# Row chunks of every fourth line, and transposed scores by four heads in 128 rows

## What was changed

The lines of a row chunk are now every fourth line of the image (those with the same remainder by 4) instead of 14 neighbouring ones. The scratch for values has the layout of the chunks, so a partition is stored in one run of 1792 B and the second convolution reads it in such runs. Channels of queries and keys keep the order of the weights, so a head's 8 channels are neighbouring rows. The operands of the transposed scores hold four heads in 128 rows (q high, q low, q high, q low against k high, k high, k low, k low): two matmuls of 4 heads, each with the high and low products in one, take the place of two matmuls of 8 heads. These operands are staged by more and smaller copies: eight for `q4` and eight for `k4` in each unit. GpSimd issues all of `fill_q`, the `k4` copies and five of eight heads of `fill_k`; SyncE the rest. One of the four buffers of exp results moves.

```diff
         def ordered(dst, src, n, at, less=None):
             def view(t):
-                return t[0:n, at:at + C].rearrange("p (d s) -> p d s", d=KD)
-            a = src[0:n, 0:C].rearrange("p (s d) -> p d s", d=KD)
+                return t[0:n, at:at + C]
+            a = src[0:n, 0:C]
...
-        k_hi2 = [sb(f"k_hi2{w}", [128, UW], BF16) for w in range(2)]
-        k_lo2 = [sb(f"k_lo2{w}", [128, UW], BF16) for w in range(2)]
+        k4 = [sb(f"k4{w}", [128, 2, UW], BF16) for w in range(2)]
-        q_hilo = [sb(f"q_hilo{w}", [128, UW], BF16) for w in range(2)]
+        q4 = [sb(f"q4{w}", [128, 2, UW], BF16) for w in range(2)]
...
             if rows:
-                return dram.rearrange("b (g l) q c -> (b g) q l c", l=LINES)[4 * i.at + v]
+                return dram.rearrange("b (l g) q c -> b g q l c", l=LINES)[i.at, v]
...
-        K_SP, K_POOL = range(0, 4), range(4, NH)
-        Q_SP, Q_POOL = range(0, 4), range(4, NH)
+        K_SP, K_POOL = range(0, 3), range(3, NH)
...
+        def every_fourth(t, first, e):
+            return bass.AP(tensor=t[:, :, :].tensor, offset=(2 * first + e) * UW, ap=[[8 * UW, 32], [1, UW]])
         def fill_k(eng, i, w, heads, s_in):
...
             for s in heads:
-                eng.dma_start(head_rows(kx[w], KX_ROW[w], s, KD, s * UW), head_rows(qk_hi[w], UW, C + s, KD, 0)).then_inc(s_in[w], 16)
+                eng.dma_start(kx[w][KD * s:KD * s + KD, s, :], qk_hi[w][C + KD * s:C + KD * s + KD, :]).then_inc(s_in[w], 16)
-        def fill_q(eng, i, w, heads, s_in):
-            wait(eng, hq_in[w], unit_count(i, 32))
+        def fill_q(eng, i, w):
+            wait(eng, q4_in[w], unit_count(i, 128))
             wait(eng, st_done, cnt(i, 2 * w + 1, 7, 7 - 28))
-            for s in heads:
-                eng.dma_start(head_rows(qx[w], QX_ROW[w], s, 2 * KD, s * UW),
-                              head_rows(q_hilo[w], UW, s, 2 * KD, 0)).then_inc(s_in[w], 16)
+            for s in range(NH):
+                rows = slice(32 * (s % 4), 32 * (s % 4) + 32)
+                eng.dma_start(qx[w][rows, s, :], q4[w][rows, s // 4, :]).then_inc(qx_in_sw[w], 16)
+        def fill_k4(eng, i, w, e):
+            wait(eng, qk_low, cnt(i, 2 * w + 1, 2, 2))
+            wait(eng, st_done, cnt(i, 2 * w + 1, 7, 7 - 28))
+            rows = slice(C + 32 * e, C + 32 * e + 32)
+            for y, part in enumerate((qk_hi[w], qk_hi[w], qk_lo[w], qk_lo[w])):
+                eng.dma_start(every_fourth(k4[w], y, e), part[rows, :]).then_inc(k4_in_sw[w], 16)
...
             def store_v(i, v):
...
                 for r in range(2):
-                    sp.dma_start(dst[:, PAIRS * r:PAIRS * r + PAIRS, :],
-                                 vf[u][64 * r:64 * r + L, :].rearrange("p (j c) -> p j c", c=C)).then_inc(v_io[u], 16)
+                    sp.dma_start(v_d[i.at, v, r], vf[u][64 * r:64 * r + L, :]).then_inc(v_io[u], 16)
...
             def queries(i, w):
...
-                sp.dma_start(q_hilo[w][0:C, :], qk_hi[w][0:C, :]).then_inc(hq_in[w], 16)
-                sp.dma_start(q_hilo[w][C:2 * C, :], qk_lo[w][0:C, :]).then_inc(hq_in[w], 16)
-            def keys_twice(i, w):
...
-                for y in range(2):
-                    sp.dma_start(k_hi2[w][C * y:C * y + C, :], qk_hi[w][C:2 * C, :]).then_inc(k2_in[w], 16)
-                    sp.dma_start(k_lo2[w][C * y:C * y + C, :], qk_lo[w][C:2 * C, :]).then_inc(k2_in[w], 16)
+                for e in range(2):
+                    for y, part in enumerate((qk_hi[w], qk_lo[w], qk_hi[w], qk_lo[w])):
+                        sp.dma_start(every_fourth(q4[w], y, e), part[32 * e:32 * e + 32, :]).then_inc(q4_in[w], 16)
...
         # GpSimd
             def body(i, v):
...
-                n2 = chunk(i, v, 2)
+                n2, n3 = chunk(i, v, 2), chunk(i, v, 3)
                 if v % 2 == 0 and is_there(*n2):
-                    fill_q(pool, n2[0], 1 - w, Q_POOL, qx_in_sw)
-                if v % 2 == 0 and is_there(*n4):
-                    fill_k(pool, n4[0], w, K_POOL, kx_in_sw)
+                    fill_q(pool, n2[0], 1 - w)
+                    fill_k4(pool, n2[0], 1 - w, 0)
+                if v % 2 and is_there(*n1):
+                    fill_k4(pool, n1[0], 1 - w, 1)
+                if v % 2 and is_there(*n3):
+                    fill_k(pool, n3[0], w, K_POOL, kx_in_sw)
...
         # TensorE, scores_t
-                for n, k in enumerate((k_hi2[w], k_lo2[w])):
+                for e in range(2):
+                    four = slice(4 * e, 4 * e + 4)
                     for r in range(2):
                         ln = line_of(v, r, j)
-                        ins = pe.matmul(out[64 * r:64 * r + L].rearrange("p (s q) -> p s q", q=L),
-                                        k[:, L * ln:L * ln + L], q[:, :, ln, :], start=False, stop=n == 1)
+                        ins = pe.matmul(out[64 * r:64 * r + L].rearrange("p (s q) -> p s q", q=L)[:, four, :],
+                                        k4[w][:, e, L * ln:L * ln + L], q[:, four, ln, :], start=False, stop=e == 1)
...
         # second convolution
+            return src_d[q, (r + 2) % RB].rearrange("a w t -> w a t")[26 * s:26 * s + 30]
...
-    v_d = scratch("v_scratch", [B, H, W, C], F32)
+    v_d = scratch("v_scratch", [B, RB, 2, W, PAIRS * C], F32)
```

More of the change, by code:

```diff
@@ L92, in __init__ @@
         self.q_unit1 = self.inputs[:, KXW:KXW + UW]
+        self.prob2 = self.inputs[:, KXW + UW:KXW + UW + 2 * S8].bitcast(F32).rearrange("p (s q) -> p s q", q=L)
         self.band_row, self.input_row = band, 4 * pixels
@@ L591, in attention_phase @@
         mm = [sb(f"mm{u}", [128, PAIRS * NH], BF16) for u in range(2)]
-        prob = [sb(f"prob{t}", [128, NH, L], F32) for t in range(3)] + [setup.mask_f[0]]
+        prob = [sb(f"prob{t}", [128, NH, L], F32) for t in range(2)] + [setup.shared.prob2, setup.mask_f[0]]
         rec = [sb(f"rec{u}", [128, PAIRS * NH], F32) for u in range(2)]
@@ L612, in attention_phase @@
         kx_in_sw = [sem(f"kx_in_sw{w}") for w in range(2)]
-        qx_in = [sem(f"qx_in{w}") for w in range(2)]
         qx_in_sw = [sem(f"qx_in_sw{w}") for w in range(2)]
         qu_in = [sem(f"qu_in{w}") for w in range(2)]
-        hq_in = [sem(f"hq_in{w}") for w in range(2)]
-        k2_in = [sem(f"k2_in{w}") for w in range(2)]
+        q4_in = [sem(f"q4_in{w}") for w in range(2)]
+        k4_in_sw = [sem(f"k4_in_sw{w}") for w in range(2)]
         mx_first = sem("mx_first")
@@ L632, in lines, with row_lines @@
             return (t if isinstance(t, bass.AP) else t[:, :]).rearrange("p (l q) -> p l q", q=L)
+        def row_lines(i, v):
+            return xn[i.at][:, :].rearrange("p (l g q) -> p g l q", l=LINES, g=G)[:, v]
         def by_line(i, t):
@@ L833, in queries @@
                 wait(sp, qk_low, cnt(i, 2 * w + 1, 2, 2))
-                wait(sp, qx_in[w], unit_count(i, 16 * len(Q_SP), -16 * len(Q_SP)))
-                wait(sp, qx_in_sw[w], unit_count(i, 16 * len(Q_POOL), -16 * len(Q_POOL)))
-                sp.dma_start(q_hilo[w][0:C, :], qk_hi[w][0:C, :]).then_inc(hq_in[w], 16)
-                sp.dma_start(q_hilo[w][C:2 * C, :], qk_lo[w][0:C, :]).then_inc(hq_in[w], 16)
-            def keys_twice(i, w):
-                wait(sp, qk_low, cnt(i, 2 * w + 1, 2, 2))
-                wait(sp, st_done, cnt(i, 2 * w + 1, 7, 7 - 28))
-                for y in range(2):
-                    sp.dma_start(k_hi2[w][C * y:C * y + C, :], qk_hi[w][C:2 * C, :]).then_inc(k2_in[w], 16)
-                    sp.dma_start(k_lo2[w][C * y:C * y + C, :], qk_lo[w][C:2 * C, :]).then_inc(k2_in[w], 16)
+                wait(sp, qx_in_sw[w], unit_count(i, 16 * NH, -16 * NH))
+                for e in range(2):
+                    for y, part in enumerate((qk_hi[w], qk_lo[w], qk_hi[w], qk_lo[w])):
+                        sp.dma_start(every_fourth(q4[w], y, e), part[32 * e:32 * e + 32, :]).then_inc(q4_in[w], 16)
             def first():
@@ L850, in first @@
                 queries(i, 0)
-                fill_q(sp, i, 0, Q_SP, qx_in)
-                keys_twice(i, 0)
                 store_v(i, 0)
@@ L858, in first @@
                 store_v(i, 2)
-                sp.wait_ge(q_clear, 1)
             def body(i, v):
                 w = v // 2
[L863 to L867, removed]
+                n3, n4 = (chunk(i, v, d) for d in (3, 4))
+                loads = is_there(*n4) and not n4[0].rows
+                if loads and v > 0:
+                    load_v(*n4)
                 if is_there(*n3) and n3[0].rows:
@@ L871, in body @@
                     store_o(*chunk(i, v, -1))
-                if is_there(*n4) and not n4[0].rows:
+                if loads and v == 0:
                     load_v(*n4)
[L874 to L877, removed]
+                if v % 2 == 0 and is_there(*n4):
+                    keys_and_units(n4[0], w)
+                if v % 2 and is_there(*n3):
+                    queries(n3[0], w)
             loop(sp, body, first)
@@ L890, in first @@
```

(37 more changed lines are left out.)

6 lines of the change are left out of this document (removed).

## What the kernel has to compute

```python
x = x + _dwconv(x, pos_w, pos_b)                       # 3 x 3
# _masa, on _layernorm(x, ln1_g, ln1_b):
q = x @ q_w + q_b
k = (x @ k_w + k_b) * SCALE
v = x @ v_w + v_b
lepe = _dwconv(v, lepe_w, lepe_b)                      # 5 x 5
attn_w = softmax(einsum('bhqnd,bhknd->bhnqk', qh, kh) + mask_w)
vw = einsum('bhnqk,bhknd->bhnqd', attn_w, vh)
attn_h = softmax(einsum('bqwnd,bkwnd->bwnqk', qh, kh) + mask_h)
out = einsum('bwnqk,bknwd->bqwnd', attn_h, vw)
out = (out.reshape(b, h, w, NH * KD) + lepe) @ out_w + out_b
# then x + out, a layer norm, and an MLP with GELU and 256 hidden channels
```

## Where the time went without the edit

| | |
|---|---|
| time, median of 3 | 366.33 us |
| the profiled execution's own time | 366.23 us |
| its span in the profile (slowest core) | 364.4 us |
| spans of the cores | 359.1 to 364.4 us |
| TensorE matmuls busy | 283.6 us (78%) |
| VectorE busy | 251.6 us (69%) |
| ScalarE busy | 229.2 us (63%) |
| GpSimd busy | 175.9 us (48%) |
| transposed scores, mask matmuls, two groups of 112 | 21.6 and 21.4 us |
| transposed scores, key matmuls, four groups of 112 | 21.7, 21.6, 21.1 and 20.9 us |
| DMA packets | 82833, 38.14 MB; 74328 of them under 512 B |

### Profiler output for the unedited kernel

How to read it: one execution, slowest core, us unless ns; L and a number is a source line. 1 busy time by engine, 2 the same in 40 slices (tenths; PEclk the granted TensorE clock), 3 DMA queues, 4 the chain that set the end, 5 groups by cost and what they waited for, 6 DMA issues and landing times. The chain is left out here.

```text
span 364.4 us, 12635 instructions; the slowest of 8 cores (359.1 to 364.4 us)
## 1 busy us (share of the span) xinstructions
PE 283.6 (78%) x5206; PEld 210.3 (58%) x5206; DVE 251.6 (69%) x472; ACT 229.2 (63%) x409; POOL 175.9 (48%) x244
## 2 busy tenths in 40 slices
PE   2977601545699999899889999999498956677994
PEld 2766601421367777567767676776376956545663
DVE  4949989667676677878787576651199595888721
ACT  5994764466676676967357676645199425368871
POOL 8689898472233331315105051310195970269960
PEclk9999755565589999999699999999755796769998
DMA  3962057605767677767436676722189355001222
GB/s 77 180 152 49 5 119 147 142 9 138 148 147 150 134 156 151 168 128 168 109 90 139 144 163 126 172 33 37 29 149 194 61 105 73 4 1 26 47 50 64
DMA packets 82833, 38.14 MB, mean 105 GB/s; under 512 B 74328, under 2 KB 76696, under 8 KB 82776
## 3 DMA queue, kind: packets, MB, share of 16 engines
q1 hardware_dynamic: 79092, 34.62, 46.7%
q0 software_dynamic: 3008, 2.60, 2.8%
q10 hardware_dynamic: 676, 0.11, 0.2%
HBM read 9.08 MB, written 8.03 MB: 47 GB/s over the span
## 5 line engine op out<-in xcount | busy, mean ns | idle before, releaser
L1203 DVE TENSOR_REDUCE att_mm<-att_s_ps 128x8 bf16<-128x448 f32 x112 | 69.1, 622 | 35.5 <-PE att_s_ps L983 31.1
L1112 ACT ACTIVATE att_prob<-att_st_ps 128x448 f32<-128x448 f32 x84 | 45.6, 542 | 30.0 <-PE att_st_ps L1017 29.4
L1034 PEld LDWEIGHTS att_pv_ps<-set_vx,att_prob 128*56 128x56 f32 x1344 | 42.8, 134 | 17.3 <-ACT set_mask_f L1112 7.8
L1034 PE MATMUL att_pv_ps<-set_vx,att_prob 128*56 128x18 f32 x1344 | 45.4, 206 | 2.6 <-ACT set_mask_f L1112 1.3
L777 POOL DMA_DIRECT2D band_lo<-att_mneg x16 | 8.3, 525 | 72.0 <-ACT att_mneg L1100 64.6
L983 PE MATMUL att_s_ps<-band_hi,set_q_unit 120*56 120x448 bf16 x112 | 23.9, 418 | 5.0 <-DVE att_mm L1203 2.8
L1094 ACT ACTIVATE att_qk_hi<-att_pj,set_bias 128x392 bf16<-128x392 f32 x32 | 18.8, 587 | 13.0 <-PE att_pj L934 12.1
L1126 ACT ACTIVATE set_vx<-att_vf 56x224 f32<-56x224 f32 x64 | 25.8, 403 | 1.7 <-DMA att_vf<-row_attention 0.6
L934 PE MATMUL att_pj<-xn,set_w 128*64 128x392 bf16 x128 | 20.2, 398 | 7.4 <-DVE att_pj L1223 3.6
L1184 DVE SCALAR_TENSOR_TENSOR att_qk_lo<-att_pj,set_bias,att_qk_hi 128x392 bf16<-128x392 f32 x32 | 19.7, 621 | 8.2 <-ACT att_qk_hi L1094 8.1
L1112 ACT ACTIVATE set_mask_f<-att_st_ps 128x448 f32<-128x448 f32 x28 | 15.2, 543 | 15.3 <-PE att_st_ps L1017 15.2
(11 more groups left out here) (226 smaller groups left out, 828.6 us busy)
## 6 DMA issues: line engine op xcount, KB each, us to landing
att_k_hi<-att_qk_hi SPq DMA_DIRECT2D x16, 196.0 KB, 3.4
att_k_lo<-att_qk_lo SPq DMA_DIRECT2D x16, 196.0 KB, 4.4
pos_total<-inputs SPq DMA_DIRECT2D x4, 448.0 KB, 7.0
inputs<-in_x SPq DMA_DIRECT2D x16, 105.0 KB, 4.1
inputs<-v_scratch SPq DMA_DIRECT2D x16, 105.0 KB, 3.3
x_scratch<-pos_total SPq DMA_DIRECT2D x16, 98.0 KB
att_q_hilo<-att_qk_hi SPq DMA_DIRECT2D x8, 196.0 KB, 3.0
att_q_hilo<-att_qk_lo SPq DMA_DIRECT2D x8, 196.0 KB, 4.1
```

Of the source, the lines that this page charges most:

```text
L1034: ins = pe.matmul(pv_ps[v % 2][64 * h:64 * h + L, 18 * (4 * j + a):18 * (4 * j + a) + 18], prob[n % 4][:, 4 * h + a, :], vx[v][:, at:at + ...
L1112: act.activation(out, src, ACT.Exp).then_inc(exp_done, 1)
L1203: dve.tensor_reduce(mm[v % 2][:, NH * j:NH * j + NH], s_ps[j % 2][:, 0:S8].rearrange("p (s k) -> p s k", k=L), AX.X, ALU.max).then_inc(max ...
```

## Measured

Change in run time: +3.2%.

The changed kernel takes 378.41 us (median of 4 runs, 375.71 to 387.26), against 365.81 us for the kernel before in the same sessions. The ratio is 1.0319, with a 95% interval of 1.0273 to 1.0364: it is slower by 12 us, and lies outside the predicted range. The profiled execution took 380.7 us, its slowest core 378.9 us.

What follows compares the result with a forecast made beforehand. TensorE and a short loop through ScalarE were taken to set the pace where the change acts. From 366.3 us, minus 12 for narrower stages, plus 4 for queues and start, minus 1 for layout gave 357; predicted 358 us, 349 to 367.

Steps and rivals of the forecast that it cites:

- slower: Whole kernel: the outcome in which the change makes it take longer than before, given a chance of 0.15.
- The narrower stages save 0.19 us in every two pairs: Transposed scores: two key stages of 224 columns instead of 448 cost TensorE 0.19 us less per pair, won where only the first counts.
- That makes 12 us over the kernel: Transposed scores, whole kernel: 56 x 0.19 = 10.6 us won, more in chunks with projections; taken as 12 us.
- the steady cycle: Transposed scores, exp and value products: two pairs take about 2.4 us, with TensorE idle 0.30 us before the products.
- the chunks with projections: Chunks with projections in TensorE's gap before the value products: more is won there, within the 12 us, no separate size.
- GpSimd's queue and the longer start cost 4 us together: Odd chunks and kernel start: GpSimd's copies land about when wanted, sixteen issues precede the first transposed scores; 4 us lost for both.
- The layout of the value scratch saves 1 us: Second convolution: longer runs of the value scratch shorten its load, whose wait is mostly building bands; 1 us won.
- the strongest rival: Attention: GpSimd's queue late by 2 us or more at eight units, wider gaps lower TensorE's clock; 372 us, slower at 0.15.

## Afterwards

### Why the prediction was wrong

It forecast 358 us (its sum of terms gives 357), a gain of 8 us, and gave "slower" a chance of 15%. The kernel took 378.4 us, 12 us more than before.

**The main cause** is the copies within the on-chip memory that stage queries and repeated keys for the transposed scores. The change doubles the bytes of the query copies (two steps, 32 rows to a head instead of 16; 44.6 MB moved instead of 38.1) and puts most of the issuing on GpSimd, one after the other at 0.50 to 0.54 us each. With these copies left out, for all but the first image, the changed kernel took 363.0 us, 15 us less; the kernel before took 364.5 us without its own, 1.5 us less. Every other part of the change stayed in that run. The order of the copies is part of it: with queries staged earlier and all keys issued earlier, the same bytes took 372.7 us. The rest, 10 us, stayed in every order tried, and may be order or bytes.

- *The narrower stages save 0.19 us in every two pairs.* Right where nothing else is in the way: two pairs took 2.22 us instead of 2.41, and the last chunk, which no copy disturbs, went from 6.7 to 6.1 us.
- *That makes 12 us over the kernel.* This step failed too: about twice what was found, even without a late copy. With the copies left out in both kernels, the chunks that gained gained 6.2 us together, and others gave 4.3 us back; between the two kernels 1.6 us were left. The forecast multiplied the steady cycle by all 56 times two pairs and added something for the chunks with projections. Those six chunks got 0.7 us longer together, and the last row chunk, where VectorE is busy for 9.5 of 10 us and the narrower stages are not on the path, got 2.8 us longer; 1.3 us of that came with the new layout alone. Why the chunks with projections did not gain was not shown.
- *GpSimd's queue and the longer start cost 4 us together.* This is the term that failed. The mechanism was named, and its size was less than half of what came: 8.3 us at these places, and 15 us for the copies in all. The intervals before the first exp of each new unit of two chunks grew by 7.2 us (from 6.2 to 13.4 in sum over seven units), since GpSimd issued the second half of the keys behind the copies of the row maxima, just before the unit that wants them. At the longest of these waits it had also been held up 3.2 us for staged queries, but with that hold-up alone removed the kernel still took 376.4 us. The way to the first exp cost 1.1 us. With both the queries and the keys earlier it took 372.7 us, and with half of the keys at the end of SyncE's queue 404.2 us; moving only the keys ahead made the maxima late in their place (9.2 us of waits on one core).
- *Not in the forecast at all:* the way of the last row chunk's values through memory and back. In the kernel before it ended 0.27 us after ScalarE wanted them, which the trace of before showed. In the changed kernel it took 1.7 us longer (9.0 us against 7.3 on the slowest cores; medians 9.6 and 7.2) and was wanted earlier, and the chunk with it grew from 8.1 to 12.3 us. Without the copies the way took 6.1 us and the chunk 7.3 us. Whether it is the copies' bytes in flight or their order that slows it was not separated; the long chunk stayed in all orders that were tried (11.9 to 17.5 us).
- *The layout of the value scratch saves 1 us.* The layout part alone gave 0.9972 of the time before (0.9938 to 1.0005), nothing that can be told from none.
- *A lower clock only in the strongest rival.* It was there: 31 us of attention at 1.2 GHz in the median of the cores, none before. Part follows from the waits for copies and part does not, as the clock also fell without the copies (18 us). As far as the runs show, that part goes mostly with the narrower stages, since the new layout alone had 3 us. A kernel with 18 us of it took 363.0 us, less than before, so the low clock that stands without the copies does not make the loss. Extra matmuls that nothing needs halved it and did not shorten the kernel; what they cost themselves was not measured, and neither was the low clock's own share of the 12 us.

The strongest way to the other side was stated as eight late units of 2 us and more and a falling clock, at 372 us. Its kind is what happened, and the chance for it was too small: the forecast itself had the copies landing "about when the next scores want them", eight times over. Its size is not: in the median of the cores the seven units after the first came up to 1.9 us later than before, not 2 us each, and the way of the values, which it did not name, added 4.2 us.

### What to carry to other kernels

A shorter stage shortens the deadline of everything that was prefetched behind it. Before taking time out of the busy engine, write down for each queue its issues, their cost each, what each of them blocks on, and when its data is wanted; here 18 issues of 0.5 us, held up for 3.2 us, did not fit ahead of the next unit. An idle time of 0.27 us in front of a long round trip through memory says that the trip has no slack left. A saving found in the steady cycle is to be multiplied only by the periods in which that engine sets the pace.

### What the runs showed of the hardware

- The cost of issuing is in series and is much the same whoever bears it: 0.50 to 0.54 us for a copy of 98 KB on GpSimd, about 0.6 us on SyncE. Twelve of them in a row took 6.0 us on GpSimd (244.95 to 250.99 us in the changed kernel) and 8.3 us on SyncE (113.5 to 121.8 us with half of the keys there), while two chunks of the changed kernel took 14 to 25 us.
- In the changed kernel without copies, six of eight cores had the clock down for 17 us and two for 3 us or not at all, from the same place in the program (171.7 to 176.5 us). All eight had the same idle times of TensorE just before it, 0.7 and 1.1 us, waiting for VectorE. The cores ran the same instructions; their spans were 357.3 to 363.5 us and 355.7 and 358.0 us.
- Four more matmuls of 448 columns in every two pairs, 0.38 us of TensorE's time, halved the time at the low clock (31 to 13 us, 19 to 9 us), and the kernel was not faster in either case (ratio to the kernel before 1.0370 against 1.0319 without them, and 1.0218 against 1.0195, each pair with overlapping intervals).
